# Turning expert rows in one tile height, pairing the first row maxima, and reordering zeros, weights and stores in an attention and mixture-of-experts block

### What is the reference?

```python
def reference(x, Wqkv_w, Wqkv_b, out_w, out_b, gate_w, wi, wo):
    xn = _layernorm(x, axis=-1)
    # attention
    qkv = (xn @ Wqkv_w.T + Wqkv_b).reshape(b, s, 3, H, HD)
    q, k, v = qkv[:, :, 0], qkv[:, :, 1], qkv[:, :, 2]
    scores = jnp.einsum('bthd,bshd->bhts', q, k) * softmax_scale
    attn = jax.nn.softmax(scores, axis=-1)
    ctx = jnp.einsum('bhts,bshd->bthd', attn, v).reshape(b, s, d)
    a = ctx @ out_w.T + out_b
    # experts
    tokens = xn.reshape(-1, 256)
    gate = tokens @ gate_w.T
    probs = jax.nn.softmax(gate, axis=-1)
    mask = jax.nn.one_hot(jnp.argmax(gate, axis=-1), E, dtype=jnp.int32)
    ranks = jnp.cumsum(mask, axis=0) - mask
    mask = mask * (ranks < C).astype(jnp.int32)          # C = 320
    ...
    dispatch_data = jnp.einsum('tec,th->ech', sec_mask_f, tokens)
    h = jax.nn.gelu(jnp.einsum('ech,ehi->eci', dispatch_data, wi), approximate=False)
    expert_out = jnp.einsum('eci,eih->ech', h, wo)
    f = jnp.einsum('tec,ech->th', combine_weights, expert_out)
    return x + a + f
```

### What was edited?

The row turns use 128-row tiles throughout, the third with 64 rows of zeros that GpSimd writes once. The first expert's rows are turned and split by halves, with 6 warming products behind them instead of 30. The first maxima go out two at a time, into banks 4 and 6, in experts 3 to 7 instead of 2 to 7, and the stack loads they need move by one expert. The first weights wait for the zeros to land. SyncE, not GpSimd, loads the first expert's rows, and loads the second expert's weights between the held stores.

```diff
+        WEIGHTS_BEHIND = (9, 10, 12, 13)
-        FIRST_MAX = {2: (2, 4, 7), 3: (2, 4, 7), 4: (2, 4, 7), 5: (2, 4, 7), 6: (4, 7), 7: (1, 4)}
+        FIRST_MAX = {3: (3, 6), 4: (3, 6), 5: (3, 6), 6: (4,), 7: (4,)}
+        FIRST_BANKS = (4, 6)
...
-            sp.wait_ge(d_x[B - 1], 16)
+            sp.wait_ge(d_zero, 16)
             for k in range(4):
                 load_piece(k, 0)
             for n in range(N_QK):
                 b, m = divmod(n, QK_TILES)
                 sp.wait_ge(s_lo, n + 1)
                 if n == RING:
+                    sp.wait_ge(d_scatter, 16 * NT)
+                    load_rows(sp, 0)
                     sp.wait_ge(rows_sem(0), 32)
...
-                if n == RING + HALF:
-                    load_piece(0, 1)
-                    load_piece(1, 1)
-            load_piece(2, 1)
-            load_piece(3, 1)
+                if n in WEIGHTS_BEHIND:
+                    load_piece(WEIGHTS_BEHIND.index(n), 1)
...
+            pool.memset(xd_even[CAP - 2 * P:P, 2, :], 0.0).then_inc(s_pad, 1)
...
-            load_rows(pool, 0)
             pool.wait_ge(s_qk, N_QK)
             load_rows(pool, 1)
+            pool.memset(xd_odd[CAP - 2 * P:P, 2, :], 0.0).then_inc(s_pad, 1)
...
-            load_stack(0, (0,))
             split_output_weights()
...
-                if e == 1:
-                    load_stack(0, (1,))
+                if e in (1, 2):
+                    load_stack(0, (e - 1,))
+                if e == 2:
                     load_ones(0)
-                if e in (3, 4):
-                    load_stack(1, (e - 3,))
+                if e in (4, 5):
+                    load_stack(1, (e - 4,))
...
+            def first_rows_high():
+                for kt in range(KT):
+                    act.wait_ge(s_xdT0, kt + 1)
+                    act.activation(xdT_h[:, kt, :], ps[:, row_bank(0) + kt, 0:CAP], ACT.Copy).then_inc(s_xdh0, 1)
...
+            def first_rows_low():
+                for kt in range(KT):
+                    dve.wait_ge(s_xdh0, kt + 1)
+                    dve.tensor_tensor(xdT_l[:, kt, :], ps[:, row_bank(0) + kt, 0:CAP], xdT_h[:, kt, :].bitcast(F32), ALU.subtract
+                                      ).then_inc(s_xdl0, 1)
...
+            def turn_first_rows():
+                pe.wait_ge(s_pad, 1)
+                pe.wait_ge(rows_sem(0), 32)
+                for kt in range(KT):
+                    for r, (at, _) in enumerate(ROW_TILES):
+                        last = turn(ps[:, row_bank(0) + kt, at:at + P], xd[0][:, r, kt * P:(kt + 1) * P], ident[:])
+                    last.then_inc(s_xdT0, 1)
...
-                    for r, (at, rows) in enumerate(ROW_TILES):
-                        last = turn(ps[:, row_bank(e) + kt, at:at + rows], xd[e % 2][0:rows, r, kt * P:(kt + 1) * P], ident[0:rows, 0:rows])
+                    for r, (at, _) in enumerate(ROW_TILES):
+                        last = turn(ps[:, row_bank(e) + kt, at:at + P], xd[e % 2][:, r, kt * P:(kt + 1) * P], ident[:])
...
             keep_warm(24, 3)
-            turn_rows(0)
-            keep_warm(30, 3)
+            turn_first_rows()
+            keep_warm(6, 3)
...
-                if n > 0:
-                    pe.wait_ge(s_red, n)
-                if e < E - 1:
-                    pe.wait_ge(s_xdl, e + 2)
+                if n > 1:
+                    pe.wait_ge(s_red, n - 1)
+                if n % 2:
+                    pe.wait_ge(s_gelu, HALF * e + HALF)
+                    pe.wait_ge(s_gh, HALF * e + HALF)
+                elif e < E - 1:
+                    pe.wait_ge(s_xdl, e + 1)
                 else:
                     pe.wait_ge(s_mev, 1)
-                row_maxima(*divmod(n, 8), 2)
+                row_maxima(*divmod(n, 8), FIRST_BANKS[n % 2])
...
                     if i in max_at:
-                        first_max(FIRST_OF[e] + max_at.index(i), e)
+                        for n in range(2):
+                            first_max(FIRST_OF[e] + 2 * max_at.index(i) + n, e)
```

More of the change, by code:

```diff
@@ L237, in transformer_block @@
         s_index = sem("s_index")
-        d_scatter = sem("d_scatter")
+        d_scatter, s_pad = sem("d_scatter"), sem("s_pad")
         s_bvb, s_bvp, s_bias, s_xb = sem("s_bvb"), sem("s_bvp"), sem("s_bias"), sem("s_xb")
@@ L245, in transformer_block @@
         s_yhalf = sem("s_yhalf")
+        s_xdT0, s_xdh0, s_xdl0 = sem("s_xdT0"), sem("s_xdh0"), sem("s_xdl0")
         d_xd, s_xdT, s_xdh, s_xdl = [sem(f"d_xd{n}") for n in range(4)], sem("s_xdT"), sem("s_xdh"), sem("s_xdl")
@@ L321, in head_pair @@
             return stack[lo:lo + rows, g // GPB % 2, int(is_k), first_pair(g) + 2 * pr, :]
-        FIRST_MAX = {2: (2, 4, 7), 3: (2, 4, 7), 4: (2, 4, 7), 5: (2, 4, 7), 6: (4, 7), 7: (1, 4)}
-        FIRST_OF = {e: sum(len(FIRST_MAX[i]) for i in FIRST_MAX if i < e) for e in range(E + 1)}
+        FIRST_MAX = {3: (3, 6), 4: (3, 6), 5: (3, 6), 6: (4,), 7: (4,)}
+        FIRST_OF = {e: sum(2 * len(FIRST_MAX[i]) for i in FIRST_MAX if i < e) for e in range(E + 1)}
+        FIRST_BANKS = (4, 6)
         assert FIRST_OF[E] == 16
@@ L340, in load_rows @@
             rows = xd[e % 2]
-            if after(e, 1):
-                eng.wait_ge(s_xdT, e - 1)
+            if e == 2:
+                eng.wait_ge(s_xdT0, KT)
+            elif after(e, 2):
+                eng.wait_ge(s_xdT, e - 2)
             eng.dma_start(rows[:, 0:2, :], xd_d[bass.ds(e * CAP, 2 * P), :].rearrange("(t p) d -> p t d", p=P)
@@ L448, in _ @@
             pool.iota(dump_i[:], [[P, NT]], base=SLOTS, channel_multiplier=1).then_inc(s_const, 1)
+            pool.wait_ge(s_const, 3 + 2 * E + 2)
             pool.wait_ge(s_pool, 4)
+            pool.memset(xd_even[CAP - 2 * P:P, 2, :], 0.0).then_inc(s_pad, 1)
+            pool.wait_ge(s_pad, 1)
             pool.wait_ge(d_x[B - 1], 16)
@@ L477, in _ @@
             pool.wait_ge(d_scatter, 16 * NT)
-            load_rows(pool, 0)
             pool.wait_ge(s_qk, N_QK)
             load_rows(pool, 1)
+            pool.memset(xd_odd[CAP - 2 * P:P, 2, :], 0.0).then_inc(s_pad, 1)
+            pool.wait_ge(s_pad, 2)
             split_low(2, 0)
@@ L716, in _ @@
             act.wait_ge(s_wTh, 6)
+            def first_rows_high():
+                for kt in range(KT):
+                    act.wait_ge(s_xdT0, kt + 1)
+                    act.activation(xdT_h[:, kt, :], ps[:, row_bank(0) + kt, 0:CAP], ACT.Copy).then_inc(s_xdh0, 1)
             def rows_high(e):
-                act.wait_ge(s_xdT, e + 1)
+                act.wait_ge(s_xdT, e)
                 if after(e, 0):
@@ L727, in _ @@
                     split_high(RAW_AT.index(n), 0)
-            rows_high(0)
+            first_rows_high()
             def turn_max(g):
@@ L922, in split_low @@
                                   ALU.subtract).then_inc(w_lo[k], 1)
+            def first_rows_low():
[3 more added lines that the diff above has]
+                                      ).then_inc(s_xdl0, 1)
             def rows_low(e):
-                dve.wait_ge(s_xdh, e + 1)
+                dve.wait_ge(s_xdh, e)
                 dve.tensor_tensor(xdT_l[:], ps[:, row_bank(e):row_bank(e) + 2, 0:CAP], xdT_h[:].bitcast(F32), ALU.subtract
@@ L956, in _ @@
                     split_low(LOW_AT.index(n), 0)
-            rows_low(0)
+            first_rows_low()
             dve.wait_ge(s_bvp, 1)
@@ L967, in reduce_max @@
                     dve.wait_ge(s_msplit, g - 1)
-                slot = 2 * (place_of_max(g, c) % 3) if g > 1 else 4
+                slot = 2 * (place_of_max(g, c) % 3) if g > 1 else FIRST_BANKS[c % 2]
                 dve.tensor_reduce(negm[:, g % 2, c:HG * TB:8], ps[:, slot:slot + 2, :], AX_X, ALU.max,
@@ L1208, in turn_rows @@
                 if e == 1:
+                    pe.wait_ge(s_pad, 2)
                     pe.wait_ge(s_lo, N_QK)
@@ L1235, in turn_max, with row_maxima @@
                      ).then_inc(s_mT, 1)
-            def row_maxima(g, c, slot):
+            def row_maxima(g, c, bank):
                 pr, t = divmod(c, TB)
                 for half in range(2):
-                    last = pe.matmul(ps[:, 2 * slot + half, :], head_pair(g, pr, half, False, MAX_ROW)[:, t * P:(t + 1) * P],
+                    last = pe.matmul(ps[:, bank + half, :], head_pair(g, pr, half, False, MAX_ROW)[:, t * P:(t + 1) * P],
                                      head_pair(g, pr, half, True, MAX_ROW), start=True, stop=True)
@@ L1276, in expert @@
                         pe.wait_ge(w_lo[i // HALF], e + 1)
-                    if i == 0:
-                        pe.wait_ge(s_xdl, e + 1)
+                    if i == 0 and after(e, 0):
+                        pe.wait_ge(s_xdl, e)
                     if i == 2 and e == 0:
@@ L1283, in expert @@
                         pe.wait_ge(s_gh, n - 1)
+                    if i == 2 and FIRST_OF[e]:
+                        pe.wait_ge(s_red, FIRST_OF[e])
                     for kt in range(KT):
+                        if i == 0 and e == 0:
```

(3 more changed lines are left out.)

### What did one profiled run look like?

One profiled execution on the slowest core, in us unless ns is written; L12 is line 12 of the kernel. 1 busy time (PEld: TensorE's weight loads), 2 busy tenths in 40 slices (PEclk: granted clock), 3 DMA queues, 4 the chain that ended last, 5 costly groups with the idle time before them and its releaser, 6 DMA issues.

```text
span 380.0 us, 6733 instructions
## 1 busy us (share of the span) xinstructions
PE 363.9 (96%) x2557; PEld 242.3 (64%) x2557; DVE 279.3 (74%) x369; ACT 250.4 (66%) x327; POOL 203.9 (54%) x283
## 2 busy tenths in 40 slices
PE   7999999999999999999998999999999999999993
PEld 7888778989989898889983333434443434334332
DVE  3996672548657484847457999999999999999414
ACT  1656653574838374746537777787888978787880
POOL 2104764079422525242407527986788959868440
PEclk9999999999999999999999999999999999999999
DMA  7696969996944758524108106062451618020011
GB/s 234 176 353 249 317 217 318 358 304 206 284 165 145 218 159 226 159 100 146 36 2 208 49 14 167 3 168 61 97 129 43 141 44 202 24 60 3 3 56 55
DMA packets 35564, 56.03 MB, mean 147 GB/s; under 512 B 3966, under 2 KB 22412, under 8 KB 35532
## 3 DMA queue, kind: packets, MB, share of 16 engines
q1 hardware_dynamic: 26960, 34.22, 27.5%
q0 software_dynamic: 7344, 20.20, 19.6%
q10 hardware_dynamic: 1228, 1.19, 0.9%
HBM read 37.37 MB, written 17.83 MB: 145 GB/s over the span
## 4 chain that ended last, share of the span: by engine, by line
PE 60%; POOL 10%; DVE 9%; issue 9%; DMA 8%; ACT 2%; ACTq 0%; SPq 0%; POOLq 0%; DVEq 0%
PE ps L1365 15%; PE ps L1347 10%; PE ps L1241 10%; PE ps L1095 8%; PE ps L1097 7%; PE ps L1096 7%; DMA slots_scratch<-zeros 4%; POOL slots_scratch L466 4%; DVE negm L969 4%; DVE wi_l L921 2%; PE ps L1090 2%; DMA b_rows<-in_L_attn_Wqkv_b 2%; POOL wo_l L456 2%; DMA acc<-in_L_attn_hidden_states 1%; DVE hidden L995 1%
## 5 line engine op out<-in xcount | busy, mean ns | idle before, releaser
L969 DVE TENSOR_REDUCE negm<-ps 128x2 f32<-128x1024 f32 x128 | 150.8, 1213 | 23.6 <-PE ps L1241 22.1
L792 ACT ACTIVATE probs<-ps 128x1024 f32<-128x1024 f32 x128 | 127.7, 1024 | 30.5 <-PE ps L1347 29.0
L456 POOL TENSOR_TENSOR wo_l<-raw_wo,wo_h 128x1024 fp32r<-128x1024 f32 x16 | 38.4, 2407 | 76.3 <-ACT wo_h L682 76.3
L1365 PE MATMUL ps<-probs,vslot 128*32 128x512 f32 (+1 forms) x640 | 71.4, 519 | 0.2
L1241 PE MATMUL ps<-stack 48*128 48x512 f32 x256 | 59.0, 457 | 2.8 <-DVE negm L969 2.3
L995 DVE TENSOR_TENSOR hidden<-g,hidden 128x640 fp32r<-128x640 f32 x32 | 32.2, 1005 | 38.1 <-ACT hidden L748 38.1
L1347 PE MATMUL ps<-stack 50*128 50x512 f32 x256 | 59.4, 465 | 0.4 <-ACT probs L792 0.2
L1347 PEld LDWEIGHTS ps<-stack 50*128 50x128 f32 x256 | 23.7, 183 | 44.2 <-DVE negm L969 20.7
L494 POOL DMA_DIRECT2D stack<-parts_scratch x96 | 49.1, 522 | 1.3 <-PE ps L1097 1.3
L1241 PEld LDWEIGHTS ps<-stack 48*128 48x128 f32 x256 | 24.0, 184 | 30.5 <-ACT probs L792 17.2
L1095 PE MATMUL ps<-hidden,wo_h 128*128 128x320 f32 x128 | 41.6, 325 | 0.6 <-POOL wo_l L456 0.6
(11 more groups left out here) (157 smaller groups left out, 621.6 us busy)
## 6 DMA issues: line engine op xcount, KB each, us to landing
stack<-parts_scratch POOLq DMA_DIRECT2D x96, 128.0 KB, 3.5
raw_wi<-in_L_ffn_wi SPq DMA_DIRECT2D x16, 512.0 KB, 5.7
raw_wo<-in_L_ffn_wo SPq DMA_DIRECT2D x16, 512.0 KB, 4.8
parts_scratch<-parts SPq DMA_DIRECT2D x16, 512.0 KB, 5.0
slots_scratch<-zeros POOLq DMA_DIRECT2D x1, 2560.0 KB, 15.7
acc<-in_L_attn_hidden_states SPq DMA_DIRECT2D x4, 512.0 KB, 5.6
expert_rows_scratch<-y_rows SPq DMA_DIRECT2D x8, 256.0 KB, 2.1
out<-acc SPq DMA_DIRECT2D x3, 512.0 KB, 3.3
```

Source lines behind the costliest of these rows:

```text
L456: pool.tensor_tensor(piece(k, wi_l, wo_l), piece(k, raw_wi, raw_wo), piece(k, wi_h, wo_h).bitcast(F32), ALU.subtract).then_inc(w_lo[k], 1)
L792: act.activation(probs[:, st, HP * pr:HP * pr + HP, :], ps[:, 2 * slot:2 * slot + 2, :], ACT.Exp, scale=SCALE).then_inc(s_exp, 1)
L969: dve.tensor_reduce(negm[:, g % 2, c:HG * TB:8], ps[:, slot:slot + 2, :], AX_X, ALU.max, negate=True).then_inc(s_red, 1)
L1365: last = pe.matmul(ps[32 * j:32 * j + 32, 6, col], vslot[:, u, st, j, :], probs[:, st, HP * pr + side, col], start=(st == 0), stop=(st == ...
```

### What were the times without the change?

| what | value |
|---|---|
| time, median of 3 runs | 382.69 us (381.4 to 382.73) |
| the profiled execution | 381.75 us, span 380.0 us |
| TensorE matmul busy | 363.9 us, 96% of the span |
| VectorE, ScalarE, GpSimd busy | 279.3, 250.4, 203.9 us |
| TensorE granted clock | full in all 40 slices |
| first routing indices written (VectorE, L917) | 30.03 us, lasting 0.17 |
| zeros to DRAM, issue to landing | 15.7 us |
| held stores issued by SyncE | from 57.63 us |
| TensorE's wait for wo_l from GpSimd | 0.63 us, once, before 89.61 |
| TensorE's waits for negm from VectorE, 55 to 200 us | 1.0 us in 4 waits |

### Did it help?

New time over old: 0.973, so faster.

The changed kernel takes 372.08 us (median, 371.65 to 372.55) against 382.62 us for the kernel before on the same chip: a ratio of 0.973, 95% interval 0.9711 to 0.9749. The profiled spans are 370.3 and 380.0 us, 9.7 us apart.

A forecast was written before the change was run, and what follows sets the result against it. The prediction took TensorE's instruction stream, 96% busy, as the bound. Its terms, 2.0 + 3.5 + 1.6 + 1.0 + 0.6 = 8.7 us off 382.7, gave 374.0 us, between 371.0 and 378.0.

The forecast's parts named there:

- One height for the row turns: Expert stage: six turns hold TensorE's stream 0.57 us instead of 1.08, 0.5 us for each of seven later experts, 3.5 us.
- Maxima in pairs: Expert stage: eight pairs of first maxima instead of sixteen singles save eight tile-height changes of about 0.2 us, 1.6 us.
- The four waits of 0.25 us for the maximum before: Expert stage: pairing the first maxima also removes four waits of about 0.25 us for the preceding maximum, 1.0 us.
- The front: Ahead of the expert stage: earlier scatter and shorter way to the first expert product, 2.5 us less 0.5 taken back, 2.0 us.
- the 1.6 to 1.9 of the forecast: First expert's row turns to its first product: 1.6 to 1.9 us instead of 3.0, by halves and 6 warming products.
- the 1.4 us for which TensorE idled: Before the first expert's row turns: TensorE's 1.4 us of idling goes, as the scatter starts about 1.6 us earlier.
- loading the second expert's weights among the held stores: First expert: these weights delay stores that the early experts' hidden writes need landed; 0.5 us taken back from the gain.
- Zeros first: Start of the kernel: with the first weights held back, zeros have the DMA alone and the scatter starts about 1.6 us earlier.
- the feared other side: Zeros take 15.7 us even alone, late first weights and held stores delay the tiles: some 10 us lost, about 384 us.
- The wait for the low output weights of the second expert: Second expert: stack loads leaving GpSimd's queue ahead of its low weights remove the wait at 89.6, 0.6 us.

### Why was the prediction right in sum, and where its steps missed?

The measured time, 372.08 us, is 1.9 us under the forecast of 374.0, inside the range of 371 to 378. The main cause of the gain is that TensorE, whose stream of instructions sets the end, leaves its 128-high work less often for tiles of another height: with the 64-high row turns put back in seven experts the kernel took 376.24 us (376.1 to 378.15) for 372.08, of which the trace gives 3.8 us to the turns; with the first maxima (the row maxima of the first two attention groups, products 48 rows high amid the experts' own) at sixteen single visits instead of eight pairs it took 378.6 us, of which 3.2 us are the extra visits. The two together are 7.0 of the 9.5 us that separate the two timelines. That the sum came within 2 us is in part luck, as two of its steps missed by about 2 us each, in opposite directions.

**One height for the row turns, 3.5 us: right.** The forecast took 0.5 us for each of seven experts from the gap to the next product. Putting the short turns back cost 3.77 us, 0.54 each, none of it hidden. The Trainium skill, TensorEngine Tiling (Array Packing), Key Properties, says that changing the tiling mode, not merely the tile, drains TensorE. The traces agree that the change costs time: six turns with a 64-high tile among them hold the stream for 1.08 us, six of one height for 0.57.

**Maxima in pairs, 1.6 us for the visits: mis-sized by half.** The step that failed is the price of a visit, taken as "about 0.2 us". Eight more of them, in the kernel with single visits, measured 0.40 us each beyond the products: 3.2 us. Part of the number stood in the timeline of TensorE before:

```profile
104.61 0.31 PE L1097 MATMUL ps<-hidden,wo_h 128*128 128x320 f32 x1
104.85 0.50 PE L1241 MATMUL ps<-stack 48*128 48x512 f32 x2
105.28 0.41 PE L1095 MATMUL ps<-hidden,wo_h 128*128 128x320 f32 x1
105.53 0.31 PE L1096 MATMUL ps<-hidden,wo_l 128*128 128x320 f32 x1
```

From 104.61 to 105.53 pass 0.92 us where two usual steps take 0.29, so an unwaited single adds 0.63 us. In the kernel after a pair adds 0.86. The second half of a pair costs just 0.23, so 0.40 of a single is the visit. A visit goes in and out of the other height, which is why it is counted with the row turns; but what was varied is the number of visits, and that the height alone makes their price is not shown. Nor is the price the same everywhere: the six row turns hold two visits of a 64-high tile for 0.54 us together. The four waits of 0.25 us for the maximum before went as forecast, and were worth a little more than they showed: a single with such a wait adds 0.95 us, 0.32 more than one without, 1.3 us for the four. From the third to the eighth expert the starts in the two timelines give the maxima together 4.5 us (3.2 and 1.3) where the forecast had 2.6.

**The front, 2.0 us: wrong, it gave nothing.** The first product of the first expert did come 2.18 us earlier (2.5 was forecast). From the row turns to it pass 1.66 us, within the 1.6 to 1.9 of the forecast, and with 6 warming products for 30 the granted clock stayed full from 20 to 100 us. But the turns themselves came only 0.88 us earlier: of the 1.4 us for which TensorE idled, 0.81 was left. And the forecast took back only 0.5 for loading the second expert's weights among the held stores, where two stalls of TensorE took 2.3. The hidden tiles lie over the slots that the held stores read, so ScalarE waits for those stores, and each 512 KB of weights issued ahead of them delays them. With the same weights issued behind the last four stores the second stall vanished and the first shrank to 0.3 us, and the kernel took 370.74 us, 1.3 less. The mechanism was named and its price guessed. The slack of this path stood in the trace before: by the issue and landing times there, the stores for the first hidden write had landed at 61.9 us for a write at 63.20, 1.3 us ahead, and those for the other three were 1.5 to 2.0 us ahead. The first product moved up by 2.18 us and the held stores by only 1.03 (issued from 56.60 for 57.63), so the first write had some 0.1 us of slack left before any weights were put ahead of the stores. The Trainium skill, DMA: Bandwidth & Descriptors, Issuing engines are not separate DMA queues, says that transfers issued by different engines run on the same 16 DMA engines and interleave. The trace agrees that transfers share them: the zeros took 10.1 us with the weights held back and 16.1 with the weights beside them. Between kernels with the same first stage its end differed by up to 1.33 us, so that the front gave nothing holds to about a microsecond.

**Zeros first: right as a wait, worth little as time.** The scatter of the expert rows started 1.3 us earlier than before (1.6 was forecast). With the first weights issued beside the zeros again it started 1.46 us later than in the kernel after, but the load of the first rows went out only 0.55 us later, and the kernel took 372.34 us for 372.08, which is not resolved. Of the feared other side, the zeros that take 15.7 us even alone did not occur; the second weights that hold the stores did, for most of the 2.3 us above and not for 10.

**The wait for the low output weights of the second expert, 0.6 us: gone, but it did not need the reason given.** The forecast gave it to the stack loads leaving GpSimd's queue. With those loads put back into the queue the step from the third expert's row turns to the second turning of the expert output (yT) stayed at 10.33 us, while the kernel before took 11.76. Taking the turns' 0.53 off the difference leaves 0.9 us, and GpSimd's earlier start on the second expert's weights (near 74 us instead of 78.29) was enough for it. Whether the loads' move would have been enough alone was not run; before, they stood for 3.11 us ahead of a split that came 0.63 us late, so as an estimate it would. The forecast did not have another 0.3 us between the second expert's row turns and the first yT turns, and 0.2 us from there to the third expert's row turns. Before, ScalarE waited 5.04 us for the raw output weights until 77.15 us, just ahead of taking out yT. The 0.2 us are back (5.27 us for 5.06) in the kernel that issues the weights behind the last stores, where ScalarE waits for them until 74.63; the 0.3 us are not, and that the weights made them was read from the traces only.

The misses had opposite signs. The front gave 2.2 us less than forecast; the maxima 1.9, the second weights' stage 0.8 and the turns 0.2 to 0.3 more. That leaves 0.8 us of lead beyond the forecast in the timelines (9.5 for 8.7), and the medians lie another us apart.

### What carries over to other kernels?

When one engine's stream sets the end, price each stretch as the gap between the products on either side, not as the durations of the rows: the loss at a change of tile height shows as no wait. Then pad a short tile to the common height, and put work of another height together so that it is visited once.

Before transfers are put ahead of stores, ask whose buffer the stores free and how much slack that reader has once everything upstream comes earlier.

### What did the runs show of the hardware that was not expected?

A visit of 48-high products in a stream of 128-high ones costs 0.40 us besides the products (sixteen visits of one maximum against eight of two). The two products of one maximum, on different halves of the rows (partitions from 0 and from 64), cost 0.23 us for both when the height is already set, though each streams 512 columns. A full-height product of 320 columns takes 0.147 us, which makes an estimated 0.235 for one of 512. So the two run side by side. The Trainium skill, TensorE: Matmul & The Clock Gate, Part 3: Packing small matmuls — row/col tiling, says that products on different row groups run concurrently in one array, and these rows agree.

GpSimd issues the scatter at one indirect transfer each 1.28 us, at the same pace whether it starts at 30.75 or 32.21 us, yet the start 1.46 us earlier let the next load go out only 0.55 us earlier. Which traffic holds the last packets was not tried.
